# Gates for the gathers of a recommendation tower: half a looked-up table at a time

## The diff under test

The table of gates has twenty entries for gathers 7 to 26 in place of eight, and counts halves of tables and not whole ones. Gather 8, for instance, waits for two halves in both; gather 10 waited for four and now waits for three; gather 12 had no gate of its own behind the four of gather 10, and now waits for five; gather 24 waited for sixteen and now waits for fourteen.

```diff
-GATHER_BEHIND_TABLES = {8: 1, 10: 2, 13: 3, 15: 4, 17: 5, 20: 6, 22: 7, 24: 8}
+GATHER_BEHIND_HALVES = {7: 1, 8: 2, 9: 3, 10: 3, 11: 4, 12: 5, 13: 6, 14: 7, 15: 7, 16: 8, 17: 9, 18: 10, 19: 11, 20: 11,
+                        21: 12, 22: 13, 23: 14, 24: 14, 25: 15, 26: 16}
@@
-                            if n in GATHER_BEHIND_TABLES:
-                                pool.wait_ge(half_looked, 2 * GATHER_BEHIND_TABLES[n])
+                            if n in GATHER_BEHIND_HALVES:
+                                pool.wait_ge(half_looked, GATHER_BEHIND_HALVES[n])
                             if n == GATHER_BEHIND_LOOKED:
                                 pool.wait_ge(looked_moved, NL)
```

## The program it belongs to

```python
# 26 embedding tables of 1000 to 125000 rows x 128, ids (2048, 26), float32
e = jnp.stack([tbl_0[ids[:, 0]], ..., tbl_25[ids[:, 25]]], axis=1)      # (2048, 26, 128)
sd = jnp.einsum('bfd,bd->bf', e, dense)
ss = jnp.einsum('bfd,bgd->bfg', e, e)
z = jnp.concatenate([dense, sd, ss[:, iu, ju]], axis=1)                 # pairs above the diagonal
h = jnp.concatenate([z, dense], axis=1)                                 # (2048, 607)
h = jnp.maximum(h @ W_top1 + b_top1, 0.0)                               # 512
h = jnp.maximum(h @ W_top2 + b_top2, 0.0)                               # 256
y = h @ W_top3                                                          # 1
```

## Where the time went without the edit

| | before |
|---|---|
| time, median of 3 | 81.1 us (80.82 to 81.39) |
| the profiled execution | 81.37 us |
| its span, slowest core | 79.6 us (cores 74.4 to 79.6) |
| granted TensorE clock | 1.00 on every core |
| PE busy | 69.6 us, 87% |
| DVE / ACT / POOL busy | 60% / 41% / 39% |
| chain that ended last | PE 52%, DVE 26%, issue 16%, ACT 3% |
| gathers (L229) | 30, 30.5 us busy on POOL, mean 1018 ns |
| moved by DMA | 10.07 MB; gathers 1.97 MB, table and weight loads 7.89 MB |

### Its profile

One profiled execution on the slowest core, in us unless ns is written; L12 is line 12 of the kernel. 1 busy time (PEld: TensorE's weight loads), 2 busy tenths in 40 slices (PEclk: granted clock), 3 DMA queues, 4 the chain that ended last, 5 costly groups with the idle time before them and its releaser, 6 DMA issues.

```text
span 79.6 us, 1145 instructions; the slowest of 8 cores (74.4 to 79.6 us)
## 1 busy us (share of the span) xinstructions
PE 69.6 (87%) x435; PEld 61.2 (77%) x435; DVE 47.6 (60%) x66; ACT 32.4 (41%) x61; POOL 31.1 (39%) x36
## 2 busy tenths in 40 slices
PE   2997999999999979399829998999779999999940
PEld 2654778989989957398529878999679999799820
DVE  4591069999999905996998000555835758600440
ACT  1980130606703039216084323558935655703001
POOL 2278788724887727858058206700000000000000
PEclk9999999999999999999999999999999999999999
DMA  0979999991995852989972100210000000000000
GB/s 12 157 168 306 303 299 299 321 342 54 251 340 72 274 80 47 342 217 304 367 277 74 41 0 0 66 33 0 0 8 0 0 8 0 0 0 0 0 0 1
DMA packets 3963, 10.07 MB, mean 127 GB/s; under 512 B 1043, under 2 KB 1557, under 8 KB 3957
## 3 DMA queue, kind: packets, MB, share of 16 engines
q1 hardware_dynamic: 2724, 7.89, 31.2%
q0 software_dynamic: 960, 1.97, 11.3%
q10 hardware_dynamic: 274, 0.14, 0.7%
HBM read 10.00 MB, written 0.00 MB: 126 GB/s over the span
## 4 chain that ended last, share of the span: by engine, by line
PE 52%; DVE 26%; issue 16%; ACT 3%; POOL 0%; DVEq 0%; POOLq 0%
DVE onehot L340 20%; PE ps_g L499 19%; PE ps_l L458 9%; PE ps_l L519 8%; PE ps_g L458 5%; DVE tbl_lo L329 5%; PE ps_t L552 4%; PE ps_t L479 3%; PE ps_t L559 2%; ACT own L261 1%; ACT xt L382 1%; PE ps_t L567 1%; PE ps_g L511 1%; DVE h2b L306 1%; DVE h2w L308 1%
## 5 line engine op out<-in xcount | busy, mean ns | idle before, releaser
L229 POOL DMA_INDIRECT rows<-in_tbl,ids_now x30 | 30.5, 1018 | 19.3 <-issue 6.5
L458 PE MATMUL ps_l<-onehot,raw 128*128 128x256 f32 x96 | 24.9, 417 | 1.1 <-issue 0.6
L458 PEld LDWEIGHTS ps_l<-onehot,raw 128*128 128x128 f32 x96 | 19.9, 212 | 4.8 <-DMA raw<-in_looked 1.0
L340 DVE TENSOR_TENSOR onehot<-ps_g,row_no 128x1024 fp32r<-128x1024 f32 x16 | 18.4, 1217 | 0.0
L261 DVE COPY own<-ps_g 32x224 f32<-32x224 f32 x16 | 8.6, 536 | 12.9 <-PE ps_g L499 12.7
L499 PE MATMUL ps_g<-xt 128*128 128x112 f32 x128 | 15.0, 274 | 1.3 <-ACT xt L382 1.0
L499 PEld LDWEIGHTS ps_g<-xt 128*128 128x128 f32 x128 | 14.6, 192 | 1.7 <-ACT xt L382 1.2
L410 ACT COPY xt<-ps_l 128x256 f32<-128x256 f32 x8 | 4.9, 614 | 18.6 <-PE ps_l L458 7.4
L261 ACT COPY own<-ps_g 32x224 f32<-32x224 f32 x16 | 8.6, 540 | 7.2 <-PE ps_g L499 7.1
L329 DVE TENSOR_TENSOR tbl_lo<-raw,tbl_hi 128x1024 fp32r<-128x1024 f32 x5 | 6.1, 1222 | 8.0 <-issue 7.4
L340 DVE TENSOR_TENSOR onehot<-ps_t,row_no 128x1024 fp32r<-128x1024 f32 x6 | 7.0, 1216 | 0.8 <-PE ps_t L567 0.8
(11 more groups left out here) (48 smaller groups left out, 53.2 us busy)
## 6 DMA issues: line engine op xcount, KB each, us to landing
raw<-in_looked SPq DMA_DIRECT2D x11, 512.0 KB
w<-in_w_rows SPq DMA_DIRECT2D x2, 512.0 KB
w2s<-in_w SPq DMA_DIRECT2D x1, 512.0 KB
rows<-in_tbl,ids_now POOLq DMA_INDIRECT x30, 2.5
w<-in_w_rows SPq DMA_DIRECT2D x1, 256.0 KB
rows<-in_dense ACTq DMA_DIRECT2D x1, 128.0 KB
w3s<-in_w SPq DMA_DIRECT2D x1, 128.0 KB
b2s<-in_b SPq DMA_DIRECT2D x1, 128.0 KB
```

The source lines that it names most:

```text
L229: pool.indirect_dma_start(rows[:, u, s, :], None, tables[f], bass.IndirectOffsetOnAxis(ids_now[:, u, f:f + 1], 0)).then_inc(gathered[u][g] ...
L340: nc.vector.tensor_tensor(onehot[:, n % RING], ids_k.unsqueeze(1).broadcast_to([P, HALF, B]), row_no[:, h * HALF:(h + 1) * HALF].unsqueeze ...
L458: last = nc.tensor.matmul(looked_in[k][:, 0:B], part[:, h * HALF + c, :], hot if k in split else hot.bitcast(F32), start=(h == 0 and c == ...
```

## Forecast, written ahead of the run

The prediction took TensorE's work through eleven looked-up tables to be paced by the tables' own feed. It summed 81.1 + 0 for the gathers, less a tenth for table loads, to 81.0 us, range 80.1 to 82.1.

## On the chip

Slower: a run takes 1.9% more time than it did.

| | before | after |
|---|---|---|
| time, median | 81.25 us (80.82 to 81.87, 4 runs) | 83.43 us (82.19 to 84.78, 4 runs) |
| ratio, 95% interval | | 1.0191 (1.0103 to 1.028) |
| the profiled execution | 81.37 us | 82.19 us |
| spans, cores 0 to 3 | 77.7, 77.0, 78.4, 79.6 us | 80.4, 80.2, 78.2, 80.3 us |
| spans, cores 4 to 7 | 76.1, 75.0, 76.0, 74.4 us | 76.2, 74.9, 74.4, 76.2 us |

The change makes the kernel slower by 1.9%. The ratio leaves out the two slow runs after (84.5 and 84.78 us), in each of which one of cores 0 to 3 had a mean clock of 0.95 to 0.96, while all four runs together give 83.43 / 81.25 = 1.027.

What follows compares the result with a forecast made beforehand.

Steps and rivals of the forecast that it cites:

- which gathers would come earlier: GpSimd's gathers during the table stage: eleventh up to 2 us earlier, eighteenth up to 1.8, twenty-fifth up to 2.4; last three unmoved.
- the sum on the path is about zero: Table stage, about 12 to 44 us: gathers issued earlier or later add 0 to 81.1 us; no stop there blamed on a gather.
- The 0.1 us taken off for table loads that meet fewer gathers: Table loads: a tenth of a us saved because they meet fewer gathers in a burst, giving 81.0 us.
- The 4.63 us that ScalarE waited for the fifth table: ScalarE's wait for table results before rounding the eighth table; TensorE's 1.30 us stop before that table was traced to it.
- The strongest way to the other side: Earlier gathers share DMA engines with table loads; ScalarE rounds one table 1.21 us later: 82.3 us; slower by over 1%: 0.20.

## Looking back

### Why the prediction was wrong

The main cause: on cores 0 to 3, the increments by which TensorE tells the other engines that a table is done come late while GpSimd issues gathers, and the loosened gates let gathers go where GpSimd had paused. With every gate taken away an increment came up to 24 us late and the kernel took 101.8 us; with the twenty gathers left out it took 78.1 us, and TensorE went through the tables on those four cores at the pace of the others. The changed kernel took 83.4 us against 81.25 (ratio 1.019, 1.010 to 1.028). Its loosened gates alone gave a ratio of 1.039 (1.027 to 1.052), its tightened ones alone 0.999 (0.996 to 1.002), and as many waits with the old counts 1.008 (0.994 to 1.023).

- That nothing of the work changes, and which gathers would come earlier, was right: on core 3 the eleventh, eighteenth and twenty-fifth came 1.0, 1.7 and 2.5 us earlier, against a forecast of up to 2, 1.8 and 2.4, and no stop of TensorE is put down to a gather.
- The step that failed is "the sum on the path is about zero": the price of issuing a gather earlier was put at nothing, since no stop was put down to one. The price isn't in waiting for the gather. It lies in increments of TensorE that come late, and in what hangs on them: the bank that ScalarE has to empty, the next table to be rounded, and after a long stop the clock. On core 0 it was a stop of 2.38 us for such a bank, 1.0 us at a clock of 0.53, and a stop of 0.76 us in the middle of a table in which TensorE waited for no count, less a stop of 0.81 us that core had before. The 0.1 us taken off for table loads that meet fewer gathers shows in no run.
- The 4.63 us that ScalarE waited for the fifth table was read as the pace of the tables. It was already the symptom. TensorE's own timeline had that table's matmuls over at 24.9 us, and the copy began at 29.2 us. Setting the end of the producer beside the start of its waiter would have shown 4 us with no work in it.
- The strongest way to the other side was named at 82.3 us, not far below the measured 83.4. That nearness is luck, for its mechanism was wrong: gathers and table loads sharing the DMA engines. Without gates the DMA engines were 20 to 24% busy while TensorE stood still, and gathers of a sixteenth of the bytes took the same 101.8 us.
- Only one core was read, the slowest. The cores differed: 4 to 7 had 28.1 us where 0 to 3 had 29.6 to 32.5 us in the same stretch of the same program, which says that the loss isn't in the program's own dependences. The range, up to 82.1 us, was for that reason too narrow above.

Why the gates of before are better is in part a reading of the traces: they count on the same counter that comes late. When a count is late, a gate at a whole table stops GpSimd, and with it the cause. A gate that asks for half a table less is passed sooner, so on core 0 eight gathers ran on from 31.1 to 40.9 us with no pause, where before there had been one of 1.4 us; core 2 lost a pause of 1.65 us in the same place. With it the ninth table's result was moved 4.8 and 4.7 us after its last matmul on these two cores, and 0.4 and 0.3 us before the change. The sum of GpSimd's pauses isn't the measure: on core 0 it was 2.4 us before and 2.7 us after. No gate was tried alone, so which of the loosened ones costs the time stays open.

What stays open is what holds up TensorE's increments, and why only on cores 0 to 3. That it is at TensorE is seen: increments of VectorE, ScalarE and GpSimd are recorded within 0.04 us on every core, and on cores 0 to 3 TensorE also stops inside tables, where it waits for nothing. The traces of these cores also lose records: before, 680 to 741 updates of counters were recorded on each of them against 1263 to 1266 on each of the others, where the program is the same. The Trainium skill's page "NOTIFIC — the notification-queue block", section "Overflow: three behaviours, one of which stalls the engine", says that the block which writes such records can hold up the engines that produce them. The lost records are compatible with that, but no run here shows it. Their number doesn't go with the delay either: without gates, where the delay was largest, 762 to 786 were recorded on each of cores 0 to 3, more than before; and with the twenty gathers left out 838 to 872 against 945 to 947 on the others, still fewer though no table's count was late. Whether the kernel loses the time when nothing is recorded wasn't tried, and it is the rival that is left. Another page of the Trainium skill, "DMA: Bandwidth & Descriptors", section "SWDGE vs HWDGE vs iDMA", says that a gather's descriptors are computed by cores of GpSimd for every transfer; the time being the same with a sixteenth of the bytes fits a cost per gather, though not which part of it.

### What to carry to other kernels

A transfer with lots of slack isn't always free to be issued early: here it delayed the signals that everything else waits for, so a gate can be worth keeping though no one waits for what it holds back. When a waiter starts long after its producer's last instruction, the time is in the signal and not in the producer; compare the same wait on a core of the other die before pricing it. And a tuned gate is well judged by its limits, no gate and no gathers, which here gave 101.8 and 78.1 us: at most 3 us were left to win by better gates, and 21 to lose.

### What the runs showed of the hardware

- An increment of TensorE came up to 24 us late (19.0 to 42.8 us, core 3) on cores 0 to 3 while gathers were issued 1.21 to 1.25 us apart, and within 0.02 us on cores 4 to 7 with the same program and the same spacing. It was still outstanding 5.7 us after the last of those gathers.
- In the same executions no recorded increment of VectorE, ScalarE or GpSimd came more than 0.04 us late on any core.
- On cores 0 to 3 TensorE also stopped inside half a table, with no count to wait for: up to 0.76 us in the changed kernel, up to 2.33 us without gates, never on cores 4 to 7 and never with the twenty gathers left out.
- The effect doesn't go by bytes: at 4 GB/s (8 columns) as at 52 GB/s (128 columns), both took 101.8 us.
- TensorE's clock fell to 0.53 for the 3.1 us that followed a 3 us stretch with TensorE busy for 0.62 us; without gates it was at 0.50 from 25 to 42.7 us, after a stop of 11.5 us had begun at 19.5, and a table took 5.37 us in place of 3.62.
